# Epsilon and the division by 1024 of two norms move from GpSimd into the scale and bias of ACT's square

## The diff under test

For norms 2 and 3 the kernel before has ACT form the sum of squares S, and GpSimd compute S/1024 + 1e-5 in one instruction and its power of -0.5 in the next. The changed kernel has ACT square (x/32 + c), where c is the constant sqrt(1e-5/1024). For norm 3 the bias also holds the negated first mean over 32, and a new small GpSimd instruction in `norm1` computes it once per tile. The centred values sum to nearly zero along a row, so the cross term is nearly zero too, and the row's sum is S/1024 + 1e-5. GpSimd takes the power of it directly. Norms 1 and 4 keep the two instructions.

```diff
+RSQ_D = 1.0 / 32
+EPS_EACH = float(np.sqrt(EPS_LN / D))
...
+    epsr_s = A("epsr_s", [128, 1], F32)
     nm1_s = A("nm1_s", [128, NG], F32)
+    nm3_s = A("nm3_s", [128, NG], F32)
...
                 small(rstd(0, r1_s[j][:], ag_s[j][:, 1:2], 1.0))
                 small(e.tensor_scalar(nm1_s[:, g:g + 1], ag_s[j][:, 0:1], -1.0, 0.0,
                                       ALU.mult, ALU.add))
+                small(e.tensor_scalar(nm3_s[:, g:g + 1], ag_s[j][:, 0:1], -RSQ_D, EPS_EACH,
+                                      ALU.mult, ALU.add))
                 settle()
...
-                rstd(1, r2_s[j][:], ss_s[j][:, 0:1], 1.0 / D).then_inc(g_r2, 1)
+                e.tensor_tensor(r2_s[j][:], ss_s[j][:, 0:1], pw_s[:], ALU.pow).then_inc(g_r2, 1)
...
                 e.wait_ge(a_s3, g + 1)
-                small(rstd(2, r3_s[j][:], ss_s[j][:, 1:2], 1.0 / D))
+                small(e.tensor_tensor(r3_s[j][:], ss_s[j][:, 1:2], pw_s[:], ALU.pow))
                 settle()
...
+            e.memset(epsr_s[:], EPS_EACH).then_inc(v_const, 1)
...
-                e.activation(junk(), ps_att(g)[:], AF.Square, accum_out=ss_s[j][:, 0:1]
-                             ).then_inc(a_s2, 1)
+                e.activation(junk(), ps_att(g)[:], AF.Square, bias=epsr_s[:], scale=RSQ_D,
+                             accum_out=ss_s[j][:, 0:1]).then_inc(a_s2, 1)
...
-                e.activation(junk(), x1_b[g % 5], AF.Square, bias=nm1_s[:, g:g + 1],
+                e.activation(junk(), x1_b[g % 5], AF.Square, bias=nm3_s[:, g:g + 1], scale=RSQ_D,
                              accum_out=ss_s[j][:, 1:2]).then_inc(a_s3, 1)
```

More of the change, by code:

```diff
@@ L916, in _ @@
             e.tensor_copy(wk_b[:], xb_b[0][:]).then_inc(v_w, 1)
-            e.wait_ge(v_const, 3)
+            e.wait_ge(v_const, 4)
             for T in range(SLOTS):
```

## The program it belongs to

```python
def _layernorm(x, axis=-1, eps=1e-5):
    m = jnp.mean(x, axis=axis, keepdims=True)
    v = jnp.var(x, axis=axis, keepdims=True)
    return (x - m) / jnp.sqrt(v + eps)

def attn(query):                        # 16 heads of 64, phi(x) = elu(x) + 1
    q, k, v = query @ Wq, query @ Wk, query @ Wv          # per head
    kv, z = sum_s(phi(k) * v), sum_s(phi(k))
    return (phi(q) @ kv / (phi(q) @ z + 1e-6)) @ Wo

def ffn(x):
    return jnp.tanh(x @ weight @ aux_weight1 @ aux_weight2 + bias)

x = x + _layernorm(attn(_layernorm(x)))     # norms 1 and 2
x = x + _layernorm(ffn(_layernorm(x)))      # norms 3 and 4
```

## Baseline

| what | us |
|---|---|
| time, median of 3 (lowest, highest) | 491.6 (490.38, 492.24) |
| time of the profiled execution | 491.97 |
| its span, slowest core (all cores 484.5 to 489.6) | 489.6 |
| PE busy | 386.7 (79%) |
| ACT busy | 348.9 (71%) |
| GpSimd (POOL) busy | 312.2 (64%) |
| DVE busy | 284.3 (58%) |

### One profiled run, no edit

How to read it: one execution, slowest core, us unless ns; L and a number is a source line. 1 busy time by engine, 2 the same in 40 slices (tenths; PEclk the granted TensorE clock), 3 DMA queues, 4 the chain that set the end, 5 groups by cost and what they waited for, 6 DMA issues and landing times.

```text
span 489.4 us, 9697 instructions; the slowest of 8 cores (484.5 to 489.6 us)
## 1 busy us (share of the span) xinstructions
PE 386.7 (79%) x2704; PEld 196.0 (40%) x2752; DVE 284.3 (58%) x343; ACT 348.9 (71%) x494; POOL 312.2 (64%) x494
## 2 busy tenths in 40 slices
PE   0434498988788887996788888998999989989971
PEld 0323344544434443442434434443444444444430
DVE  2344457889789944566665685676455364353323
ACT  1567647998788664786568869786888877676663
POOL 4567757785352656467788675676676776667655
PEclk9999999999999988999999999999999999999987
DMA  7999998554262246335522723652743554743204
GB/s 166 264 227 256 244 252 270 170 178 134 62 159 88 79 130 184 99 135 118 186 105 95 178 90 119 148 170 90 182 165 99 161 176 150 199 149 112 86 0 171
DMA packets 29875, 73.95 MB, mean 151 GB/s; under 512 B 4480, under 2 KB 12800, under 8 KB 29824
## 3 DMA queue, kind: packets, MB, share of 16 engines
q1 hardware_dynamic: 22848, 51.85, 34.7%
q10 hardware_dynamic: 4608, 16.78, 10.6%
q0 software_dynamic: 2368, 4.72, 6.9%
HBM read 60.88 MB, written 16.91 MB: 159 GB/s over the span
## 4 chain that ended last, share of the span: by engine, by line
PE 25%; issue 23%; POOL 20%; DVE 11%; ACT 9%; DMA 8%; POOLq 1%; ACTq 1%; DVEq 1%; SPq 0%
PE PS_H L538 11%; PE PS_A L538 7%; POOL r_s L423 7%; POOL ve_s L421 6%; DMA first<-x 5%; DVE big_aq L882 5%; DMA xb_b<-wt 3%; PE PS_K L538 3%; PE PS_G L538 2%; POOL big_aq L495 2%; POOL mb_s L490 2%; ACT exq_b L1014 2%; ACT junk_b L1081 1%; DVE kf_b L813 1%; DVE bn_s L803 1%
## 5 line engine op out<-in xcount | busy, mean ns | idle before, releaser
L538 PE MATMUL PS_H<-big_wt,xn2t_b 128*128 128x512 bf16 x426 | 99.4, 379 | 3.7 <-ACT den_s L1047 2.6
L423 POOL TENSOR_TENSOR r_s<-ve_s,pw_s 128x1 f32<-128x1 f32 x128 | 83.1, 649 | 19.2 <-POOL ve_s L421 0.4
L421 POOL TENSOR_SCALAR ve_s<-ss_s 128x1 f32<-128x1 f32 x96 | 32.3, 337 | 61.1 <-ACT junk_b L1081 44.7
L1081 ACT ACTIVATE junk_b<-big_aq,nm_s 128x1024 bf16<-128x1024 f32 x32 | 36.8, 1150 | 47.6 <-DVE big_aq L882 47.4
L538 PE MATMUL PS_A<-big_a,qf_b 128*128 128x512 bf16 x244 | 59.8, 393 | 10.4 <-DVE big_aq L882 9.7
L882 DVE SCALAR_TENSOR_TENSOR big_aq<-PS_A,r_s,xb_b 128x1024 f32<-128x1024 f32 x24 | 30.8, 1284 | 56.7 <-POOL r_s L423 56.7
L538 PEld LDWEIGHTS PS_H<-big_wt,xn2t_b 128*128 128x128 bf16 x432 | 40.8, 98 | 49.8 <-issue 5.7
L889 DVE SCALAR_TENSOR_TENSOR big_aq<-big_aq,r_s 128x1024 f32<-128x1024 f32 x31 | 39.6, 1277 | 19.8 <-POOL big_aq L466 19.8
L813 DVE SCALAR_TENSOR_TENSOR kf_b<-ex_b,kf_b 128x1024 bf16<-128x1024 bf16 x32 | 44.0, 1374 | 12.1 <-ACT ex_b L1004 11.5
L828 DVE SCALAR_TENSOR_TENSOR qf_b<-exq_b,qf_b 128x1024 bf16<-128x1024 bf16 x32 | 46.4, 1450 | 4.8 <-ACT exq_b L1014 4.8
L421 POOL TENSOR_SCALAR ve_s<-ag_s 128x1 f32<-128x1 f32 x32 | 16.0, 501 | 50.3 <-DVE ag_s L806 49.8
(11 more groups left out here) (113 smaller groups left out, 744.6 us busy)
## 6 DMA issues: line engine op xcount, KB each, us to landing
first<-x ACTq DMA_DIRECT2D x32, 512.0 KB, 4.2
xb_b<-x SPq DMA_DIRECT2D x32, 512.0 KB, 3.7
y<-big_aq SPq DMA_DIRECT2D x31, 512.0 KB, 2.8
rdbc_b<-rden_scratch SPq DMA_DIRECT2D x16, 512.0 KB, 7.2
xb_b<-wt SPq DMA_DIRECT2D x8, 512.0 KB, 13.5
xb_b<-wo SPq DMA_DIRECT2D x8, 512.0 KB, 7.6
big_a<-a POOLq DMA_DIRECT2D x1, 2048.0 KB, 45.6
big_aq<-a POOLq DMA_DIRECT2D x1, 2048.0 KB, 75.9
```

Of the source, the lines that this page charges most:

```text
L421: small(e.tensor_scalar(ve, var, scale, float(EPS_LN), ALU.mult, ALU.add))
L423: return e.tensor_tensor(dst, ve, pw_s[:], ALU.pow)
L538: return e.matmul(out, lhsT, rhs, start=start, stop=stop, skip_group_check=True)
L1081: e.activation(junk(), x1_b[g % 5], AF.Square, bias=nm1_s[:, g:g + 1], accum_out=ss_s[j][:, 1:2]).then_inc(a_s3, 1)
```

## Measured

Run time went down by 1.7%.

The changed kernel takes 482.65 us (median; 482.29 to 483.04), beside 491.92 us for the kernel before measured with it. The ratio is 0.9826 (95% interval 0.9807 to 0.9846), so it is faster by 1.7%, or 8.6 us at the ratio. The prediction was 487.1 us, 4.5 us faster.

What follows compares the result with a forecast made beforehand. The prediction took a serial loop through DVE, ACT and GpSimd, with TensorE close to it, to bound the kernel from about 358 to 460 us. It summed 3.0 + 1.5 + 0.7 - 0.7 = 4.5 us faster: 487.1 us, range 483.0 to 491.5.

Steps and rivals of the forecast that it cites:

- The loop, and 0.68 us per tile: Serial loop between residual adds, about 358 to 460 us: two GpSimd operations of 0.34 us leave it, 0.68 us per tile.
- The gain in the late stage: About 358 to 460 us: the loop would give 8.8 us, TensorE idles only 6.15 us; half counted, 3.0 us.
- the second bound: TensorE from about 358 to 460 us, busy 49.52 of 53.00 us and 46.33 of 49.00 us at full clock.
- The gain from 173 to 358 us: 173 to 358 us, where several engines take turns at setting the pace: 1.5 us won.
- No gain from the stalled operations: Small GpSimd operations longer than 0.19 us (mean 0.337 us): the power then meets whatever stalled them, so no more counted.
- The last tiles: The last tiles, with two such steps on the path: 0.7 us won.
- The new operation: 32 new GpSimd operations in the first norm, 10.8 us of GpSimd time: 0.7 us lost, mostly while first tiles are filled.
- the shorter loop was counted as 5.2 us: The gains together: 3.0 us from about 358 to 460 us, 1.5 us from 173 to 358 us, 0.7 us in the last tiles.

Runs made afterwards that it cites:

- two halves: Norm 2's half alone (norm 3 unchanged, no new operation): 0.9842 of the kernel before; norm 3's half alone (norm 2 unchanged, new operation included): 0.9959.

## Afterwards

### Why the direction was right and the size was half

**The main cause.** The kernel is faster because two small GpSimd operations left the serial loop that runs from one tile's residual add on DVE to the next. Each of them cost 0.34 us from its start to that of the power behind it. Where GpSimd set the pace, the residual adds stood 8.50 us apart before; they stand 8.13 us apart with norm 2's operation taken out alone, 8.16 us with norm 3's alone, and 7.79 us with both, so 0.71 us per tile. Against this the change puts one new small operation into the first norm. With it left out, and the third norm's sum not centred, the kernel takes 0.9737 of the time before (12.9 us won) and not 0.9826 (8.6 us won), so the new operation gives back 4.3 us of what the loop won.

**The loop, and 0.68 us per tile: right.** The prediction named the loop from the rows of one tile and priced it at 2 x 0.34 us. The runs show 0.71 us.

**The gain in the late stage, counted as 3.0 us: measured 5.1 us.** The prediction took TensorE for the second bound, found it idle for 6.15 us in two windows of 102 us, and counted half of that. The bound was right and the half was wrong. In the changed kernel TensorE is idle for only 2.06 us in the matching windows, so two thirds of its idle time was waiting for this loop and not switching between its own steps. What is left to win is small: from 427 to 454 us TensorE is busy for 27.00 of 27.00 us, at 7.35 us per tile, and on each of the eight cores the last residual add comes 2.7 us behind its last attention matmul.

The spacing of the residual adds alone would mislead here. At the end it went from 7.76 to 7.46 us, and what sets it there is a second loop, through ACT's squares and tanh. Norm 3's operation taken out alone gives 0.03 us of spacing, since it is not on ACT's loop. Norm 4's small operation left out as well gives nothing. The bias tile of norm 2's square, taken away, gives exactly its 0.09 us (7.37 us). But with both operations out TensorE runs without a gap beside that loop and sets the end: without the bias tile the last four steps together are only 0.09 us shorter. With norm 3's operation taken out alone, TensorE is still idle for 0.43 us in three of these steps on the median core, so there ACT's loop does hold it.

**The gain from 173 to 358 us, counted as 1.5 us: measured 7.7 us.** This is the largest miss. The term had no row under it; "several engines take turns" was taken for "little is won". The prediction also put most of the removed work behind 358 us, though 18 of the 31 steps from one residual add to the next lie ahead of it. The same loop runs there, around longer slots: ahead of 24 of the residual adds DVE waited 56.7 us in the kernel before and 47.5 us in the changed one (one core each), and all but 0.1 us of it ended on the power of norm 2. Its two halves alone win 5.7 and 4.6 us in that stretch, and with the new operation left out the whole change wins 8.9 us there. Some of it is TensorE's clock. Six of the eight cores of the kernel before have a stretch of 3.4 us at the lower of its two levels, 1.2 GHz, from 288 to 294 us, and no core of the changed kernel has it. The two cores without it took 182.4 and 182.6 us from tile 0 to 18 and the six with it 183.6 to 184.6 us, so of the 7.7 us about 6 us remain on cores without it. Whether the shorter loop kept the clock up was not tested.

**No gain from the stalled operations: partly wrong.** The small operations that left were often far longer than 0.19 us, and the prediction held that the power would inherit the whole stall. It inherits much of it: norm 3's power has a mean of 933 ns now, where an undisturbed one takes 0.55 us. But from the first of norm 3's small operations to its third, the mean over 32 tiles of one core fell from 1.58 us to 1.10 us, by 0.48 us and not by 0.34. Without a stall that way takes 1.06 us before and 0.72 us after. Before, 20 of the 32 tiles were over 0.3 us longer than that, and after, 16. So the loop that has one instruction fewer, and so other start times, met the stall less often or for a shorter time, which gave the other 0.14 us.

**The last tiles, counted as 0.7 us: measured 0.1 us** by the last residual adds and the ends of the cores.

**The new operation, counted as 0.7 us: measured 4.3 us.** The prediction put its cost where the first tiles are filled. It lies in the stage of the first norm, up to 173 us, where GpSimd's norm 1 is on the path of TensorE's transposes: each tile gets 0.27 us longer from the negated mean to the large operation, and TensorE's waits for norm 1 from 60 to 175 us are 6.8 us with the operation and 3.6 us without. With the same operation moved behind the large one, off that path, the kernel wins 11.1 us in place of 8.6 us. So 2.5 of the 4.3 us are the place of the operation and not GpSimd's load. Counted from the moment at which TensorE's clock first reached its upper level (60 to 69 us), the first residual add comes 107.8 to 109.0 us later in the four kernels with nothing new ahead of the large operation, and 110.6 to 111.6 us later in the four with it. In the latter, 11 of the 32 cores also fall back to the lower level for 3.4 us or more before that add, and in the former none of 32. The remaining 1.8 us lie behind the first residual add, and their cause stays open.

**What the sum missed altogether: ACT's price.** The constant bias is a 128x1 tile, and norm 2's square takes 1113 ns with it where it took 1023 ns. It has a scale now too, which costs nothing, as it is still 1024 ns with the scale alone. Taking the bias away wins 1.2 us at the ratios, but the intervals overlap.

**The sum.** By the two traces the terms are 5.1 + 7.7 + 0.1 - 1.6 = 11.3 us on the median core; the slowest core's span fell by 9.3 us, from 489.6 to 480.3 us. The first residual add differs by some 2 us between kernels that are the same up to there (174.9 to 176.9 us), so the new operation's share of that is taken from the runs that leave it out, and not from one pair of traces. The gains of the two halves don't add up either: behind the first residual add norm 2's half wins 9.8 us, norm 3's 7.0 us and both 12.9 us. From tile 18 to 30 the reason is TensorE, whose idle time falls from 6.2 us to 2.7, 4.4 and 2.0 us in them; ahead of tile 18 it was not looked into. That the time still came out at the edge of the range is luck in part, as two misses have opposite signs: the shorter loop was counted as 5.2 us and won 12.9 us, and the new operation was counted as 0.7 us and cost 4.3 us.

### What to carry to other kernels

When a loop over several engines sets the pace, write down every parallel loop that closes in the same period, with its start-to-start sum. An operation on all of them is worth its whole time, and one on a single loop only the distance to the next loop. An added small operation is priced in its own stage, by who waits for the instruction behind it there. If somebody does, it belongs behind the large instruction and not ahead of it. A stretch in which the idle time of the busiest engine ends on the loop that gets shorter can give most of it back, here 4.1 of 6.15 us. Once that engine has no gap left, a shorter spacing of the other engines' instructions no longer moves the end.

### What the runs showed of the hardware

- A Square on ACT over 128x1024 from PSUM takes 1023 ns without a bias tile, 1024 ns with a constant scale alone, and 1113 ns with a constant scale and a 128x1 bias tile. The Trainium skill, "ScalarE: Activation LUTs", section "What ACT_TABLE_LOAD costs", states about 93 ns for each 128x1 pointer operand; the traces agree, with 1113 - 1024 = 89 ns.
- A small GpSimd operation that began beside a DVE instruction with two tiles in SBUF as inputs ended only after it. In the changed kernel the power of norm 3 took 1.46 us and ended 0.41 us after DVE's instruction did:

```profile
422.37 1.27 DVE L895 SCALAR_TENSOR_TENSOR big_aq<-big_aq,r_s 128x1024 f32<-128x1024 f32 x1
422.59 1.46 POOL L494 TENSOR_TENSOR r_s<-ss_s,pw_s 128x1 f32<-128x1 f32 x1 [1.28 <-ACT junk_b L1088]
```

  The residual add, which reads PSUM, did not stretch the small operations beside it: the powers that began under it took 547 to 555 ns on the eight cores of the changed kernel. The Trainium skill, "SBUF — State Buffer", section "🔬 SBUF: two separate sides", describes an exclusive lock on a port pair that the two engines share, held against GpSimd's reads by a DVE instruction with two SBUF inputs; the traces agree in these rows. No run here took the DVE instruction away, so the cause itself was not tested.
- In the kernel before, a 128x1 operation on GpSimd is busy 0.19 us, but costs 0.34 us from start to start with a dependent one behind it (422.74 - 422.40 us). In the changed kernel one more independent operation ahead of a wait costs 0.27 us (1.54 - 1.27 us).
